# Running the expert layers and the joins inside the gather loop of a graph-attention and mixture-of-experts kernel

**Profiler page.** How to read it: one execution, slowest core, us unless ns; L and a number is a source line. 1 busy time by engine, 2 the same in 40 slices (tenths; PEclk the granted TensorE clock), 3 DMA queues, 4 the chain that set the end, 5 groups by cost and what they waited for, 6 DMA issues and landing times. The chain is left out here.

```text
span 3103.7 us, 40728 instructions
## 1 busy us (share of the span) xinstructions
PE 1514.1 (49%) x5619; PEld 924.5 (30%) x5620; DVE 1417.1 (46%) x3886; ACT 593.1 (19%) x1424; POOL 2032.9 (65%) x2230
## 2 busy tenths in 40 slices
PE   1750353443443434443544344444444328999970
PEld 1540121121221211211222112122222117998870
DVE  8730353535354543554454555555555520113625
ACT  0400001010101101101110111111111115666752
POOL 2466777777777777777777777777777744003716
PEclk9855676676766766766766666766676659999995
DMA  5524444444444444444444444444444475224624
GB/s 157 186 87 113 117 116 132 114 132 116 132 114 132 114 129 132 115 128 128 131 115 129 128 129 128 129 129 128 126 128 130 155 255 211 71 69 142 218 93 142
DMA packets 224461, 409.87 MB, mean 132 GB/s; under 512 B 49663, under 2 KB 141865, under 8 KB 224262
## 3 DMA queue, kind: packets, MB, share of 16 engines
q0 software_dynamic: 98640, 276.64, 31.4%
q1 hardware_dynamic: 96564, 101.08, 10.1%
q10 hardware_dynamic: 29216, 31.73, 2.9%
HBM read 316.78 MB, written 94.17 MB: 132 GB/s over the span
## 5 line engine op out<-in xcount | busy, mean ns | idle before, releaser
L815 POOL DMA_INDIRECT arena<-table,nbr x1643 | 1583.1, 964 | 494.3 <-issue 494.0
L1067 PE MATMUL bank<-arena,ident 128*128 (+1 forms) x1712 | 854.0, 663 | 989.3 <-DVE arena L950 989.3
L1067 PEld LDWEIGHTS bank<-arena,ident 128*128 128x128 f32 x1712 | 362.0, 215 | 1446.3 <-DVE arena L950 994.8
L950 DVE TENSOR_TENSOR arena<-arena,bank x428 | 488.4, 1213 | 8.2 <-issue 8.2
L1347 POOL DMA_INDIRECT taken<-queue_out,slot x98 | 97.7, 997 | 312.4 <-DVEq L1464 220.7
L919 DVE TENSOR_TENSOR logit<-arena,recb 128x512 f32<-128x512 f32 x49 | 33.9, 693 | 514.1 <-DMA arena<-table,nbr 513.1
L1555 PE MATMUL bank<-xT,w_now 128*128 128x128 f32 x1824 | 230.7, 281 | 16.1 <-ACT xT L1501 16.1
L1555 PEld LDWEIGHTS bank<-xT,w_now 128*128 128x128 f32 x1824 | 219.1, 197 | 18.2 <-ACT xT L1501 16.4
L1565 PE MATMUL bank<-arena,hT 128*128 x912 | 219.5, 384 | 4.6 <-DVE rows_out L1421 4.6
L1421 DVE TENSOR_TENSOR rows_out<-bank,b_b 128x256 f32<-128x256 f32 x114 | 48.4, 424 | 346.5 <-DMA queue_out<-rows_out 315.5
L1565 PEld LDWEIGHTS bank<-arena,hT 128*128 128x128 f32 x912 | 167.3, 194 | 23.8 <-issue 5.2
(11 more groups left out here) (237 smaller groups left out, 1910.2 us busy)
## 6 DMA issues: line engine op xcount, KB each, us to landing
arena<-table,nbr POOLq DMA_INDIRECT x1643
queue_in<-zeros SPq DMA_DIRECT2D x49, 384.0 KB, 3.6
arena<-in_L_ffn_w_dram ACTq DMA_DIRECT2D x32, 512.0 KB, 10.9
rows_in<-queue_in SPq DMA_DIRECT2D x114, 128.0 KB
queue_out<-rows_out ACTq DMA_DIRECT2D x114, 128.0 KB
queue_out<-zeros SPq DMA_DIRECT2D x49, 256.0 KB, 4.0
xy<-xy_out SPq DMA_DIRECT2D x49, 256.0 KB, 4.0
xy_in<-xy SPq DMA_DIRECT2D x49, 256.0 KB, 2.8
```

What stands on the lines that cost most here:

```text
L815: nc.gpsimd.indirect_dma_start(rows[p][:, s, :], None, table[:, :], bass.IndirectOffsetOnAxis(ap=nbr[:, p, s:s + 1], axis=0)).then_inc(row ...
L950: nc.vector.tensor_tensor(slots, slots, prob[:, bass.ds(i * GS, GS), :].unsqueeze(3).to_broadcast([P, GS, H, HD]), ALU.mult).then_inc(weig ...
L1067: last = nc.tensor.matmul(ps_sum[p][:, :].rearrange("p (s d) -> p s d", s=2), ident[:], rows[p][:, bass.ds(i * GS + c, 2), 0:D], start=(st ...
```

**Starting point.**

| what | value |
|---|---|
| time, median of 3 runs | 3106.21 us (3106.13 to 3106.38) |
| profiled execution, time | 3105.57 us |
| profiled execution, span | 3103.7 us |
| granted TensorE clock, mean | 0.725 |
| busy: GpSimd / TensorE matmul / VectorE / ScalarE | 2032.9 / 1514.1 / 1417.1 / 593.1 us |
| last indirect DMA of the gather stage's part 0 dispatch issued | at 2507.07 us |

**Reference program.**

```python
# graph attention: each node sums over its incoming edges
h = einsum('nf,fhd->nhd', layernorm(x), W)
e = leaky_relu(a_src[src] + a_dst[dst], 0.2)
alpha = exp(e - segment_max(e)[dst]) / segment_sum(exp(e - e_max[dst]))[dst]
x = x + relu(segment_sum(h[src] * alpha, dst) + bias)
# experts: the two best of 16 for each node
y = layernorm(x)
topk_vals, topk_idx = top_k(y @ gate_w + gate_b, 2)
moe = sum over the two of softmax(topk_vals) * (relu(y @ w1[e] + b1[e]) @ w2[e] + b2[e])
out = x + layernorm(y + moe) * gamma + beta
```

**Modification.** The separate function `experts` is gone. Inside the loop over the 49 blocks (b), from block 2 on GpSimd dispatches the rows of block b-2; the nodes are cut into six parts of eight blocks (the last has nine), and each expert has a fixed region in each half of the input queue, so that a row's place is known at once. From block 9 on, each iteration runs one burst of two pairs of queue blocks (four blocks of 128 rows, 32 steps for a part, padded with spare rows), and from block 17 on the join of block b-17. The weights of the two queue blocks of a pair are loaded from DRAM for each pair. The bursts of the last part and the remaining joins run behind the loop. The clearing of the queues by zeros is replaced by one blank block at the tail of each expert's rows.

```diff
-        build_graph(nc, ctx, locals())
-        attend(nc, ctx, locals())
-        experts(nc, ctx, locals())
+        build_graph(nc, ctx, locals())
+        attend(nc, ctx, locals())
...
+    FIRST_BURST = PS + 1
+    FIRST_JOIN = 2 * PS + 1
+        w1_now = sb("w1_now", [P, 2, DC, F])
+        w2_now = sb("w2_now", [P, 2, FC, D])
+        def once(eng, b, low, body):
+            if not isinstance(b, int):
+                with eng.If(b > low - 1):
+                    body(eng.snap((b + (64 - low)) & 63).with_bounds(min_val=0, max_val=NB - 1 - low))
+            elif b >= low:
+                body(b - low)
...
+            def load_weights(e, pairs, i):
+                sp.dma_start(w1_now[:, i, :, :], w1[bass.ds(e, 1), :, :].rearrange("o (c p) f -> p (o c) f", p=P)).then_inc(w_loaded[i], 16)
+                sp.dma_start(w2_now[:, i, :, :], w2[bass.ds(e, 1), :, :].rearrange("o (c p) d -> p (o c) d", p=P)).then_inc(w_loaded[i], 16)
+                sp.dma_start(b2_now[0:1, i, :], b2[bass.ds(e, 1), :]).then_inc(w_loaded[i], 16)
...
+            def load_pair(u, h, at):
+                sp.wait_ge(pair_done, u * 2 + h + 1)
+                nc.sync.sem_inc(sp_went, 1)
+                for i in range(2):
+                    load_weights(at(owner, h, i, X - 1), u * 2 + h, i)
...
+            def feed(b, p, k):
+                q = 1 - p
+                if not (isinstance(b, int) and b == 0):
+                    store_xy(b - 1, q)
...
+                once(sp, b, FIRST_BURST + 1, second)
...
+                once(sp, b, FIRST_BURST, first)
+                once(sp, b, FIRST_JOIN, lambda t: load_xy(t, q))
...
+                once(pool, b, 2, lambda d: dispatch(d, p))
+                once(pool, b, FIRST_JOIN, lambda t: take(t, q))
+                once(pool, b, FIRST_JOIN + 2, lambda t: finish(t, q))
...
+                at_part_end(dve, b, p, k, make_lists)
+                once(dve, b, FIRST_JOIN, lambda t: join(t, 1 - p))
+                once(dve, b, FIRST_JOIN + 1, lambda t: norm(t, p))
+                once(dve, b, FIRST_JOIN - 1, lambda t: stage(t, p))
...
+            def pair(u, h, at, row):
+                n = u * 2 + h
+                if h == 0:
+                    turn(n)
+                e = [at(owner, h, i, X - 1) for i in range(2)]
+                rectify(n, 0, e[0])
+                rectify(n, 1, e[1])
+                if h == 0:
+                    turn(n + 1)
+                move_out(n, u, h)
+                store(n, h, row)
...
                 nc.scalar.activation(std[:], sq_sum[:], ACT.Sqrt, bias=eps[:, 0:1], scale=1.0 / D).then_inc(std_ready, 1)
+                once(act, b, FIRST_JOIN + 1, lambda t: spread(t, p))
...
+                def burst(u):
+                    act.wait_ge(lists_ready, part_of(u) + 1)
+                    for h in range(2):
+                        pair(u, h, lambda lists, h, i, high: listed(act, lists, u, h, i, high), out_row(u))
+                once(act, b, FIRST_BURST, burst)
...
+            def pair(u, h):
+                n = u * 2 + h
+                if h == 0:
+                    turn(n, u, 0)
+                pe.wait_ge(xT_ready, n + 2)
+                for i in range(2):
+                    pe.wait_ge(w_loaded[i], (n + 1) * 48)
+                    for f in range(FC):
+                        for c in range(DC):
+                            last = nc.tensor.matmul(ps_up[i][:, f * P:(f + 1) * P], w1_now[:, i, c, f * P:(f + 1) * P],
+                                                    xT[:, i, c, :], start=(c == 0), stop=(c == DC - 1))
+                    last.then_inc(up_done, 1)
+                if h == 0:
+                    turn(n + 1, u, 1)
+                pe.wait_ge(out_ready, n + 1)
+                for i in range(2):
+                    o = ps_down[:, i * D:(i + 1) * D]
+                    nc.tensor.matmul(o, ones_row[:], b2_now[0:1, i, :], start=True, stop=False)
+                    pe.wait_ge(hT_ready, n * 2 + (i + 1))
+                    for c in range(FC):
+                        last = nc.tensor.matmul(o, hT[:, i, c, :], w2_now[:, i, c, :], start=False, stop=(c == FC - 1))
+                last.then_inc(pair_done, 1)
```

More of the change, by code:

```diff
@@ L46 @@
 TOP = 2
[L47 to L55, removed]
+PS = 8
+PARTS = NB // PS
+LAST_PS = NB - PS * (PARTS - 1)
+STEPS = 32
+MOST_LAST = (TOP * LAST_PS * P + X * (P - 1)) // P
+LEAST_LAST = TOP * LAST_PS
+LIST = (MOST_LAST + 3) // 4 * 4
+ROWS = (LAST_PS + 1) * P
+SPARE = P
+QROWS = X * ROWS + SPARE
+OUT_ROWS = (STEPS + LIST) * P
+assert (TOP * PS * P + X * (P - 1)) // P <= STEPS and PS % 2 == 0
 B1 = 7
@@ L640, in attend @@
[L640 to L647, removed]
+        queue_base = sb("queue_base", [P, 2, X])
+        half_base = sb("half_base", [P, 2])
+        row_x = sb("row_x", [P, X])
+        length = sb("length", [P, X])
@@ new lines, in attend @@
+        blocks_i = sb("blocks_i", [P, X], I32)
+        blocks_f = sb("blocks_f", [P, X])
+        ends = sb("ends", [P, X])
+        iota_q = sb("iota_q", [1, LIST])
+        through = sb("through", [1, LIST, X])
+        passed_n = sb("passed_n", [1, LIST])
+        passed_rows = sb("passed_rows", [1, LIST])
+        owner = sb("owner", [1, 2, LIST], I32)
+        place = sb("place", [1, 2, LIST], I32)
+        blank = sb("blank", [1, 2, X], I32)
+        bursts = sb("bursts", [1, 1], I32)
+        b1_cols = sb("b1_cols", [P, X * FC])
@@ L648, in attend @@
+        joined = sb("joined", [P, 2, D])
+        final = sb("final", [P, 2, D])
+        gamma_b = sb("gamma_b", [P, D])
+        beta_b = sb("beta_b", [P, D])
+        total_j = sb("total3", [P, 2])
+        mean_j = sb("neg_mean3", [P, 2])
+        sq_sum_j = sb("sq_sum3", [P, 2])
+        std_j = sb("std3", [P, 2])
+        rstd_j = sb("rstd3", [P, 2])
         consts = sem("consts")
-        cleared = [sem(f"cleared{p}") for p in range(2)]
         pool_filled = sem("pool_filled")
@@ new lines, in attend @@
+        dispatched = [sem(f"dispatched{p}") for p in range(2)]
+        part_counted = sem("part_counted")
+        part_lengths = sem("part_lengths")
+        length_steps = sem("length_steps")
+        list_steps = sem("list_steps")
+        places_ready = sem("places_ready")
+        lists_ready = sem("lists_ready")
+        spare_blank = sem("spare_blank")
+        tails_blank = sem("tails_blank")
+        dve_went = sem("dve_went")
+        sp_went = sem("sp_went")
+        b1_turned = sem("b1_turned")
@@ new lines, in attend @@
+        b1_ready = sem("b1_ready")
+        w_loaded = [sem(f"w_loaded{i}") for i in range(2)]
+        in_loaded = [sem(f"in_loaded{h}") for h in range(2)]
+        x_turned = sem("x_turned")
+        xT_ready = sem("xT_ready")
+        up_done = sem("up_done")
+        hT_ready = sem("hT_ready")
+        pair_done = sem("pair_done")
+        out_ready = sem("out_ready")
+        out_stored = [sem(f"out_stored{h}") for h in range(2)]
+        stage_steps = sem("stage_steps")
+        join_at_ready = sem("join_at_ready")
@@ new lines, in attend @@
+        taken_loaded = [sem(f"taken_loaded{q}") for q in range(2)]
+        xy_loaded = [sem(f"xy_loaded{q}") for q in range(2)]
+        join_read = sem("join_read")
+        join_steps = sem("join_steps")
+        norm_steps = sem("norm_steps")
+        mean_ready_j = sem("mean_ready3")
+        squared_j = sem("squared3")
+        std_ready_j = sem("std_ready3")
+        final_ready = sem("final_ready")
+        final_stored = [sem(f"final_stored{q}") for q in range(2)]
+        ps_sum = [bank[0], bank[1]]
@@ new lines, in chosen_of, with at_part_end @@
+        def chosen_of(half):
+            return chosen[:, bass.ds(half, 1), :].rearrange("p o x -> p (o x)")
+        def once(eng, b, low, body):
[4 more added lines that the diff above has]
+                body(b - low)
+        def at_part_end(eng, b, p, k, body):
+            if p == 0 and not isinstance(b, int):
+                with eng.If((k & (PS // 2 - 1)) < 1):
+                    body(eng.snap(((b >> 3) + 7) & 7).with_bounds(min_val=0, max_val=PARTS - 2))
@@ L718, in part_in, with listed, listed_last, last_bursts @@
             return eng.snap((rest - (rest > size) * (rest - size)) & (2 * size - 1), min_val=1, max_val=size)
+        def listed(eng, lists, u, h, i, high):
+            if isinstance(u, int):
+                half, at = (u // PS) % 2, u % PS * 4 + 2 * h + i
+            else:
+                half, at = eng.snap((u >> 3) & 1, min_val=0, max_val=1), eng.snap((u & 7) * 4 + (2 * h + i), min_val=0, max_val=STEPS - 1)
+            return eng.value_load(lists[0:1, bass.ds(half, 1), bass.ds(at, 1)].rearrange("o a b -> o (a b)"), min_val=0, max_val=high)
+        def listed_last(eng, lists, m, h, i, high):
+            half = (PARTS - 1) & 1
+            at = 4 * m + 2 * h + i if isinstance(m, int) else eng.snap(m * 4 + (2 * h + i), min_val=0, max_val=LIST - 1)
+            return eng.value_load(lists[0:1, half, bass.ds(at, 1)], min_val=0, max_val=high)
```

(215 more changed lines are left out.)

711 lines of the change are left out of this document (235 added, 476 removed).

**Effect.** Slower: a run takes 21.2% more time than it did.

The changed kernel takes 3767.57 us (median of 4, 3759.01 to 3772.64), the kernel before in the same session 3106.3 us: a ratio of 1.2123, 95% interval 1.2099 to 1.2147. It is slower by 21%.

The account below looks back on a forecast made before the run. The consumers' chain, lengthened by serial bursts, bounds the loop: start 370 us, nine blocks 510, eight of 58 us 464, 32 of 62 us 1984, then lists 15, pairs 200, joins 45: about 3590; predicted 3580 us, range 3280 to 3850.

Parts of the forecast that it names:

- GpSimd bounds the loop before: Gather loop: 1643 slots of indirect DMA hold GpSimd for 2.08 ms, and the other engines wait for rows.
- 188 further indirect DMAs: Put into the loop on GpSimd: 94 dispatches, 64 takes, 30 stores, by 1.27 us each, 239 us.
- The chain of the consumers decides: Exponentials to end of square root: 27 us in a 42 us block, some 10 us free; a burst lengthens it.
- about 30 for the burst: Two serial pairs between square root and next exponentials: about 10 us a pair, weights 8 us and some 2 of latency.
- 4 for a join: In loop blocks that have a join, it adds 4 us to the consumers' chain.
- 58 and 62 us a block: Block length in the loop without and with joins, against some 51 us on GpSimd.
- 8 us and some 2 of latency: Load of the second pair's 2.1 MB of weights at 255 GB/s, asked for once the first pair is done.
- The order on ScalarE makes it serial: The burst stands in ScalarE's order between a block's square root and the next block's exponentials, adding about 30 us.
- 15 us for lists: Behind the loop, the lists take 15 us.
- 200 for 14 pairs: Behind the loop, 14 serial pairs of about 14 us each take 200 us.
- 45 for nine joins: Behind the loop, the last nine joins take 45 us.
- The rival, bursts hidden in the waits: GpSimd stays the bound, loop ends at about 2672 us, kernel at about 2930; chance of faster by over 0.2%: 0.10.

**Why the prediction was right.**

The main cause of the 667 us of span that the change costs: each burst of expert work was put, as a serial piece, between a block's square root and the next block's exponentials on ScalarE, in a loop where the engines behind GpSimd had only some 10 us of 42 free. With the bursts in the loop left out and all else kept, the kernel took 3087.0 us instead of 3767.57 (the kernel before 3113.03 on that chip).

Where the time went, by the exponentials of blocks 9 and 48 and the end of the span: the first nine blocks 22 us more (813.3 to 834.9), the 39 blocks from there 888 us more (1628.9 to 2517.2), the stretch behind block 48 243 us less (661.5 to 418.8). The sum is 667 us.

Point by point:

- GpSimd bounds the loop before, and 188 further indirect DMAs cost 239 us. Right: without the bursts GpSimd was the bound again and block 48 came 253 us later than before the change.
- The chain of the consumers decides: 27 us without the burst, about 30 for the burst, 3 for the gate, 4 for a join. The mechanism was right, but the prediction put these together as 58 and 62 us a block, where they add up to 60 and 64; over 40 blocks that slip is 80 us. The measured means, from ScalarE's rows of blocks 9 to 47: 26.4 us, burst 33.1 (12.9 and 20.2 for its two pairs), gate and table 4.2, a block 64.5. The join was sized too large: where there is one, it has 1.0 us to itself on ScalarE where the sum has 4, and the 26.4 us, in which its part on VectorE can lie, are only 0.6 above the 25.7 of the kernel before. The eight blocks without joins took 65.9 us each, the 31 with them 64.2. That the properly added 64 is so near to the mean is partly luck: a burst 3 us too small, a join 2 to 3 us too large, and the blocks get shorter along the loop.
- The second pair was slow not only by its wait. In one burst of the changed kernel (from 2242 us on) TensorE stood for 8.49 us until the weights had come, and its matmuls then ran at a granted clock of 0.50, 3.78 us for 16 of them against 1.95. The forecast had 8 us and some 2 of latency for the load; there it took 11.3 us from the first issue (2256.0) to the last matmuls that it held back (2267.3), and the slower matmuls were not in the sum. When the second pair's weights had buffers of their own and the load ran during the first pair, the clock stayed 1.00 in the burst read, the second pair took 10.3 us on average, a block 54.6 us and the kernel 3317.32.
- By the Trainium skill, "TensorE: Matmul & The Clock Gate", section "HAM oscillation — how this bites in real kernels", a wait for DMA between groups of matmuls lets the clock fall, so that each group starts cold. The trace agrees: 1.00 before the wait, 0.50 behind it. This rule of the Trainium skill adds nothing to the sum beyond the measured 3.78 against 1.95 us.
- The order on ScalarE makes it serial. Right: with the second pair moved behind the next block's exponentials, on ScalarE and TensorE together and with all work and traffic kept, a block took 55.2 us and the kernel 3416.35. By the Trainium skill, "PSUM — Partial Sum Buffer", section "Engine vs sequencer instructions", ScalarE's queue is strictly first in, first out. The trace agrees: the logits lay ready and VectorE waited 22 us a block for their exponentials.
- Behind the loop the forecast had 15 us for lists, 200 for 14 pairs and 45 for nine joins. All three were too small: 35 us until the first rows are turned (3405.5 to 3440.4, of it 17.17 us for sixteen blanking DMAs issued in turn), 240 us for 12 pairs (20 us each; the forecast had 14; in each of them TensorE waited 5.3 to 6.8 us for the weights and then took 5.5 to 6.7 us for 32 matmuls that take 4.00 at the full clock), and 86 us for the joins. Those came 8.1 us apart, a round of VectorE, GpSimd's indirect DMA and back for each one, where the forecast had 5.
- The rival, bursts hidden in the waits and a time of 2930 us, did not come; and its time was too good. Even with no burst in the loop at all the kernel took 3087.0 us, 0.8% under the kernel before: the 253 us of GpSimd's calls and 390 us behind block 48 eat nearly all that the old stretch of 661.5 us cost.

The time came 188 us above the 3580 forecast and inside the range of 3280 to 3850. Set against the terms of the sum: block 9's exponentials came 45 us earlier (834.9 against 880), the 40 blocks from there took 123 us more (2571 to the end of the last burst in the loop, against 2448), of which 80 are the slip in adding, and what stands behind them 105 us more (365 against 260).

What stays open: no kernel was tried that has both the buffers and the later second pair, and the part of a join on VectorE was not priced by a run of its own.

**What to carry to other kernels.**

Before work is moved into a loop to fill idle engines, look for the slack of the chain and not of the engines: here TensorE was idle for half of the time, but only some 10 us of a 42 us block could be added before the chain became the bound. That is a mean: the blocks shrink from 50 to 30 us along the loop, and in the last three VectorE waited only 0.5 us each for rows even before the change. Here, work put into an engine's in-order queue between two links of the critical chain was paid in full, even where another engine did it; put it where that queue waits for something long, as the second pair behind the exponentials (9.4 us a block), and ask for its data one step earlier (9.9 us a block). And price the merged loop's best case first: with the bursts in the loop left out altogether, this one gained 0.8%.

**What was not expected of the hardware.**

A wait of 8.49 us on TensorE cost nearly half as much again behind it: the 32 matmuls of the next layer took 7.56 us at a granted clock of 0.50 against 4.00 us at 1.00, so the wait's price was about 12 us in the burst read (9.9 us on average over 39 blocks, waits and slower matmuls together). Extra DMA traffic, on the other hand, cost nearly nothing: 192 MB in the loop and behind it, with the DMA engines at a share of 0.92 in one stretch, were worth at most 57 us of 3317, and one indirect DMA took 957 to 961 ns on GpSimd in every variant (964 before the change).
